# A feed-forward with the roles of weights and tokens exchanged, inside a float32 mixture-of-experts and delta-rule kernel

### What does this kernel compute?

```python
x = x + 0.5 * ffn(layernorm(x))
x = x + attention(layernorm(x))
x = x + 0.5 * ffn(layernorm(x))

def ffn(x):                                    # x: [1024, 256]
    scores = softmax(x @ gate_w.T)             # 16 experts
    combine = top 4 of scores, normalised, else 0      # [1024, 16]
    g = einsum('th,ehi->tei', x, w_gate)       # i: 176 inner columns per expert
    u = einsum('th,ehi->tei', x, w_up)
    a = silu(g) * u * combine[:, :, None]
    y = einsum('tei,eih->th', a, w_down)
    return y + (silu(x @ sw_gate) * (x @ sw_up)) @ sw_down    # shared: 352 inner columns
```

### Which lines change?

The inner columns go on the partitions. All inner columns are laid out as 25 chunks of 128 (three shared, the third with 96 columns; 11 for experts 0 to 7, 11 for experts 8 to 15; chunks cross the bounds of experts). A step is one chunk and one half of 512 tokens: 50 steps per feed-forward, 6 of them shared. In a step the weights are stationary and 512 tokens of `xT` move: two products each for gate and up into a bank of their own. ACT takes the silu of the gate bank, DVE multiplies with the up bank into `hr` (`act_of`). The result already has inner columns on its partitions, so `down` uses it as stationary, four times 128 tokens; the transposes and their copies are gone.

The combination weight is now a value per inner row and token, not per partition. After six steps `comb` is transposed (8 transposes, `turn_rows`), ACT copies it to `combT` (16x1024), SP writes it to a DRAM scratch, and for each of 44 routed steps SP reads back one row of 512 values per expert of the chunk into all partitions of that expert (128 rows in total, one or two transfers per step, 72 per feed-forward) into a ring of four buffers `ct`. DVE multiplies `hr` with `ct` (`weigh`).

Around it: POOL takes the first powers ahead of the semaphore start values and the clearing of `inv`; the 41 small transfers move from ACT's queue to SP's, behind the nine constants; the 72 row transfers of the first feed-forward stand in SP's queue ahead of `attention_sy`; the weights come in four loads instead of 18 and the down weights with them; `up` of the first step needs two quarters of the layernorm; the last chunk group is done half by half, so the last two quarters end together.

```diff
+        PARTS = ((0, SHARED), (SHARED, 14), (14, CHUNKS))
+        STEPS = [(c, b) for lo, hi in PARTS for b in range(B) for c in range(lo, hi)]
+        NS, ROUTED = len(STEPS), len(STEPS) - SHARED * B
+        TURN = 7
+        LOADS = ((0, 3), (3, 7), (7, 14), (14, CHUNKS))
...
         def sync(sy):
...
-            for g in range(3):
-                ffn_loads(sy, g)
+            for r in range(len(LOADS)):
+                ffn_loads(sy, r)
...
+            sy.wait_ge(zeroed, 1)
+            for c in range(BN):
+                for m, (w, bias) in enumerate((("Wb1", "bb1"), ("Wa1", "ba1"))):
+                    at = (2 * (c % 2) + m) * MLP
+                    sy.dma_start(w1[4 * c:4 * c + 3, c // 2, at:at + MLP], a[w]).then_inc(s_const, 16)
...
+            ffn_rows(sy, 0)
             attention_sy(sy)
...
+            ffn_rows(sy, 1)
...
+        def ffn_rows(sy, f):
+            if f:
+                sy.wait_ge(f_cm, ROUTED)
+            sy.wait_ge(ct_sb, 2 * (f + 1))
+            sy.dma_start(ct_scr, combT).then_inc(s_scr, 16)
+            sy.wait_ge(s_scr, 16 * (2 * f + 1))
+            for s in range(SHARED * B, NS):
+                c, b = STEPS[s]
+                k = s - SHARED * B
+                if k >= 4:
+                    sy.wait_ge(f_cm, f * ROUTED + k - 3)
+                for e, lo, hi in experts_of(c):
+                    sy.dma_start(ct[lo:hi, k % 4, :], ct_scr[e:e + 1, b * WIDE:(b + 1) * WIDE].to_broadcast([hi - lo, WIDE]))\
+                        .then_inc(s_cb[k % 4], 16)
...
         def ffn_te(te, f):
+            def up(s):
...
+                for j, done in ((0, f_gu), (1, f_up)):
+                    for k in range(KB):
+                        t = te.matmul(bank[pair_of(s) + j][0:w, :], gu_of(c)[:, k, j, 0:w], xT[:, k, b * WIDE:(b + 1) * WIDE],
+                                      start=(k == 0), stop=(k == KB - 1))
+                    t.then_inc(done, 1)
...
+            def down(s):
...
+                if c < SHARED:
+                    te.wait_ge(f_act, f * NS + s + 1)
+                else:
+                    te.wait_ge(f_cm, f * ROUTED + s - SHARED * B + 1)
+                for j in range(4):
+                    n = 4 * b + j
+                    m = te.matmul(bank[4 + n // 2][:, n % 2 * H:(n % 2 + 1) * H], hr[0:w, s % 4, j * P:(j + 1) * P],
+                                  wd_of(c)[0:w, :], start=False, stop=(c == CHUNKS - 1), skip_group_check=True)
                 m.then_inc(f_dn, 1)
...
+            layernorm_te(te, 2 * f, 0)
+            layernorm_te(te, 2 * f, 1)
+            logits_of(0)
+            logits_of(1)
+            for s in range(NS):
+                if s == TURN:
+                    turn_rows()
+                up(s)
...
+                if s >= 2:
+                    down(s - 2)
...
+            def act_of(s):
...
+                ve.tensor_tensor(hr[0:w, s % 4, :], bank[pair_of(s) + 1][0:w, :], sg[0:w, s % 2, :], ALU.mult).then_inc(f_act, 1)
+
+            def weigh(s):
+                k = s - SHARED * B
+                ve.wait_ge(s_cb[k % 4], 16 * rows_loaded(f, k))
+                ve.wait_ge(f_act, f * NS + s + 1)
+                ve.tensor_tensor(hr[:, s % 4, :], hr[:, s % 4, :], ct[:, k % 4, :], ALU.mult).then_inc(f_cm, 1)
...
+            for s in range(TURN, NS):
+                act_of(s)
+                weigh(s - 1)
...
         def gpsimd(ge):
+            ge.wait_ge(s_early, 16 * 3)
+            layernorm_ge(ge, 0)
             for s in every:
                 ge.sem_inc(s.sem, LEAD * s.per)
-            ge.memset(inv[:, :], 0.0).then_inc(inv_zero, 1)
-            ge.wait_ge(s_early, 16 * 3)
-            layernorm_ge(ge, 0)
+            ge.memset(inv[:, :], 0.0).then_inc(att_zero, 1)
```

More of the change, by code:

```diff
@@ L237, in program, with width, gu_of, wd_of @@
             every += pair
[L241 to L267, removed]
+        PARTS = ((0, SHARED), (SHARED, 14), (14, CHUNKS))
[3 more added lines that the diff above has]
+        LOADS = ((0, 3), (3, 7), (7, 14), (14, CHUNKS))
+        half_done = [max(s for s, (c, b) in enumerate(STEPS) if b == k) + 1 for k in range(B)]
+        def width(c):
+            return 2 * INTER - 2 * P if c == SHARED - 1 else P
+        def gu_of(c):
+            return gu2[:, c - 14, :, :, :] if c >= 14 else gu01[:, c, :, :, :]
+        def wd_of(c):
+            return wd2[:, c - 14, :] if c >= 14 else wd01[:, c, :]
+        def experts_of(c):
+            g, at = (c - SHARED) // 11, (c - SHARED) % 11 * P
+            return [(g * E // 2 + e, max(0, e * INTER - at), min(P, (e + 1) * INTER - at))
+                    for e in range(at // INTER, (at + P - 1) // INTER + 1)]
+        def pair_of(s):
+            return 2 * ((s + (s >= TURN)) % 2)
         N_W1 = 4 * BN + 9
@@ L297, in sync @@
             sy.wait_ge(*fin[1].of(NH - 1))
-            ffn_loads(sy, 0)
-            ffn_loads(sy, 1)
+            for r in range(3):
+                ffn_loads(sy, r)
             sy.wait_ge(wo_mm, TB // 2)
-            ffn_loads(sy, 2)
+            for r in range(3, len(LOADS)):
+                ffn_loads(sy, r)
+            ffn_rows(sy, 1)
             for q in range(4):
@@ L342, in logits_of @@
                 t.then_inc(logits, 1)
[L344 to L356, removed]
-                t.then_inc(f_gu, 1)
@@ L371, in down @@
[L371 to L382, removed]
-                m.then_inc(f_dn, 1)
@@ L385, in ffn_te @@
[L385 to L406, removed]
+            def free(slot):
+                if slot < 2:
+                    if f:
+                        te.wait_ge(x_up, 6 + 2 * slot)
+                elif slot - 2 == TURN:
+                    te.wait_ge(ct_sb, 2 * (f + 1))
+                else:
+                    te.wait_ge(f_act, f * NS + slot - 1 - (slot - 2 > TURN))
@@ new lines, in up @@
+            def up(s):
+                c, b = STEPS[s]
+                w = width(c)
+                for r, (lo, hi) in enumerate(LOADS):
+                    if c == lo and b == 0:
+                        te.wait_ge(s_fw[r], (f + 1) * 32)
+                if c == 0:
+                    te.wait_ge(ln_xT, 8 * f + 2 * b + 2)
+                free(s + (s >= TURN))
+                for j, done in ((0, f_gu), (1, f_up)):
[3 more added lines that the diff above has]
+                    t.then_inc(done, 1)
@@ L407, in ffn_te @@
+            down(NS - 2)
+            down(NS - 1)
             if f == 0:
@@ new lines, in ffn_se @@
+            layernorm_se(se, 2 * f, 0)
+            layernorm_se(se, 2 * f, 1)
+            for s in range(NS):
+                if s == TURN:
+                    se.wait_ge(f_gu, f * (NS + 1) + TURN + 1)
+                    for k in range(2):
+                        se.copy(combT[:, k * WIDE:(k + 1) * WIDE], bank[2 * (TURN % 2) + k][0:E, :]).then_inc(ct_sb, 1)
+                silu_of(s)
+                if s == 0:
+                    layernorm_se(se, 2 * f, 2)
+                    layernorm_se(se, 2 * f, 3)
+                if s == 1:
@@ L464, in ffn_se @@
                     se.wait_ge(router, f * ROUTER + 2)
                     se.activation(score[:, :, :], tmp[:, :, :], ACT.Exp).then_inc(router_exp, 1)
-                silu_of(i)
-                while t < turns_by(t, i - 1):
-                    copy_of(t)
-                    t += 1
-            for t in range(t, NT):
-                copy_of(t)
+                if f == 0 and s == half_done[0] + 5:
+                    layernorm_se(se, 1, 0)
+                    layernorm_se(se, 1, 1)
             if f == 0:
@@ L603, in sum_rows @@
             def sum_rows(q):
                 rows = x[:, 2 * q:2 * q + 2, :].rearrange("p a d -> p (a d)")
-                ve.wait_ge(f_dn, f * NT + ends[2, 2 * q + 1])
+                ve.wait_ge(f_dn, f * NS + half_done[q // 2])
                 ve.scalar_tensor_tensor(rows, bank[4 + q], 0.5, rows, ALU.mult, ALU.add).then_inc(x_up, 1)
-            def unit(g, n):
-                ne = GROUPS[g][1]
-                for e in range(ne):
-                    act_of(STEPS.index((g, n, e)))
-            for n in range(4):
-                unit(0, n)
-                logit_rows(n)
+            for q in range(2):
+                logit_rows(q)
@@ L616, in ffn_ve @@
+            act_of(0)
+            for q in range(2, 4):
+                logit_rows(q)
             scores()
-            unit(0, 4)
+            act_of(1)
             softmax()
             compare(0, E // 2)
-            unit(0, 5)
+            act_of(2)
             compare(E // 2, E)
-            unit(0, 6)
+            act_of(3)
             choose()
-            unit(0, 7)
+            act_of(4)
             combine()
-            for n in range(TB):
-                unit(1, n)
-            for n in range(4):
-                unit(2, n)
@@ L630, in ffn_ve @@
-            sum_rows(0)
-            if f == 0:
-                layernorm_rows(ve, 1, 0)
-            unit(2, 4)
-            if f == 0:
-                layernorm_out(ve, 1, 0)
```

(22 more changed lines are left out.)

204 lines of the change are left out of this document (94 added, 110 removed).

### What does the profiler show before the change?

One profiled execution on the slowest core, in us unless ns is written; L12 is line 12 of the kernel. 1 busy time (PEld: TensorE's weight loads), 2 busy tenths in 40 slices (PEclk: granted clock), 3 DMA queues, 4 the chain that ended last, 5 costly groups with the idle time before them and its releaser, 6 DMA issues. The chain is left out here.

```text
span 1836.0 us, 27565 instructions
## 1 busy us (share of the span) xinstructions
PE 1646.3 (90%) x9552; PEld 1309.8 (71%) x9552; DVE 1066.1 (58%) x1828; ACT 841.4 (46%) x2095; POOL 514.0 (28%) x802
## 2 busy tenths in 40 slices
PE   6999998557789989988988988998998899999999
PEld 4777776236678777877877877877787777777776
DVE  2322223347879878888887887888887312322222
ACT  2222222244555755765665665575664321322222
POOL 1000000011453454455355345345536300000000
PEclk9999999767999999999999999999999999999999
DMA  8000000000120120121121012112113235000000
GB/s 297 1 1 1 1 1 0 9 1 14 35 58 14 41 61 14 48 61 31 47 57 40 25 47 62 34 27 63 32 54 122 52 127 214 1 1 1 0 7 18
DMA packets 122041, 78.81 MB, mean 43 GB/s; under 512 B 56304, under 2 KB 110384, under 8 KB 121136
## 3 DMA queue, kind: packets, MB, share of 16 engines
q1 hardware_dynamic: 120864, 77.03, 14.0%
q10 hardware_dynamic: 1040, 0.02, 0.0%
HBM read 56.58 MB, written 20.46 MB: 42 GB/s over the span
## 5 line engine op out<-in xcount | busy, mean ns | idle before, releaser
L600 DVE SCALAR_TENSOR_TENSOR front<-proj,comb,front 128x176 f32<-128x176 f32 x288 | 115.3, 400 | 434.0 <-ACT front L444 434.0
L1070 PE MATMUL bank<-KQ,front 128*128 128x128 f32 x1792 | 250.9, 293 | 67.8 <-issue 42.5
L1070 PEld LDWEIGHTS bank<-KQ,front 128*128 128x128 f32 x1792 | 230.7, 204 | 79.7 <-issue 61.7
L444 ACT ACTIVATE front<-proj 128x176 f32<-128x176 f32 x288 | 91.5, 318 | 346.1 <-PE proj L355 345.9
L355 PE MATMUL proj<-back,xT 128*128 128x352 f32 x640 | 218.9, 465 | 4.5 <-ACT xT L436 2.8
L2262 DVE SCALAR_TENSOR_TENSOR front<-proj,pall,front 128x1022 f32<-128x1022 f32 x144 | 183.5, 1275 | 33.2 <-ACT front L1663 14.4
L959 PE MATMUL proj<-xT,wqkv 128*128 128x512 f32 x384 | 185.5, 628 | 19.3 <-DVE front L2262 15.9
L2889 POOL TENSOR_TENSOR front<-front 128x512 f32<-128x512 f32 (+6 forms) x112 | 57.6, 514 | 465.5 <-PE bank L1070 259.4
L355 PE MATMUL proj<-front,xT 128*128 128x352 f32 x512 | 172.6, 459 | 0.0
L2416 DVE TENSOR_TENSOR KQ<-KQ,front 128x1024 f32<-128x1024 f32 x112 | 152.3, 1360 | 10.1 <-PE bank L1070 8.3
L355 PEld LDWEIGHTS proj<-back,xT 128*128 128x128 f32 x640 | 114.7, 192 | 42.9 <-issue 5.4
(11 more groups left out here) (201 smaller groups left out, 3150.7 us busy)
## 6 DMA issues: line engine op xcount, KB each, us to landing
m_img<-back SPq DMA_DIRECT2D x16, 512.0 KB, 3.2
inv<-t_img SPq DMA_DIRECT2D x16, 512.0 KB, 4.2
back<-t_img SPq DMA_DIRECT2D x16, 512.0 KB, 5.0
o_scr<-obuf SPq DMA_DIRECT2D x15, 512.0 KB, 3.9
back<-in_w_gu SPq DMA_DIRECT2D x20, 352.0 KB, 9.4
wqkv<-in_wqkv SPq DMA_DIRECT2D x16, 384.0 KB, 4.7
front<-in_w_gu SPq DMA_DIRECT2D x16, 352.0 KB, 12.5
front<-o_scr SPq DMA_DIRECT2D x11, 512.0 KB, 6.9
```

What stands on the lines that cost most here:

```text
L444: se.activation(sg[:, i % 2, :], bank[i % 2][:, 0:INTER], ACT.Silu).then_inc(f_sg, 1)
L600: ve.scalar_tensor_tensor(act[:, u % 2, e * INTER:(e + 1) * INTER], bank[i % 2][:, INTER:2 * INTER], comb[:, n, at:at + 1], sg[:, i % 2, : ...
L1070: m = te.matmul(dst, suf[:, c * P:(c + 1) * P], right, start=True, stop=True)
```

### How long did it take before?

| | |
|---|---|
| median of 3 runs | 1844.44 us (1840.13 to 1847.72) |
| the profiled execution's own time | 1837.77 us |
| its span, first to last instruction | 1836.0 us |
| busy: PE, DVE, ACT, POOL | 90%, 58%, 46%, 28% |
| first feed-forward: first transposes, last down product ends | 14.2 us, 312.6 us |
| second feed-forward: the same | 1542.1 us, 1832.7 us |
| mean granted TensorE clock | 0.959 |

### What was predicted before the run?

Columns streaming through TensorE bound both feed-forwards; -39.0 - 7.4 + 1.0 + 0.6 + 1.0 = -43.8 us takes 1837.8 to 1794.0, given as 1797 with half the gap to the median added; range 1783 to 1817, outer bounds 1787 to 1819.

### Faster or slower?

The kernel now needs 2.5% less time.

The changed kernel takes 1793.87 us (median of 4 runs, 1792.98 to 1800.55), the kernel before in the same comparison 1842.29 us (4 runs, 1835.73 to 1847.72). The ratio is 0.9747, 95% interval 0.9716 to 0.9777. The profiled execution took 1792.98 us, its span is 1791.2 us (before 1836.0).

The account below looks back on a forecast made before the run.

Parts of the forecast that it names:

- The columns: PE's stream in both feed-forwards: price proportional to columns, whatever the shape; dropping 200 transposes gives -19.5 us per feed-forward.
- The first start: Start of the first feed-forward: first transposes 5.4 us earlier, 2.0 us less lost up to and in first products; -7.4 us.
- The row transfers: Rows read back for `weigh`: nothing in the steady part, the first set may come late; +1 us, bounds 0 and +11.
- The second start: Second feed-forward's start: waits for a second quarter, with half the seen slow-clock loss; +1.0 us (-0.3 to +2.6).
- the wait of the last unit: End of each feed-forward: PE's wait of about 1 us for DVE and ACT disappears; -1.0 each.
- the term that I took by it, +2.3: Second feed-forward's start: alternative term by the skill's default lower clock, +2.3 us instead of the +1.0 taken.
- The ends: Both feed-forwards' ends: last unit's wait goes, two quarters ending together cost 1.9 and 0.7; together +0.6 us (-1 to +2).
- What moved at no cost: ACT's issues on SP (counted elsewhere), POOL's start values and clearing, SP's clearing and head 0 loads: hidden, no cost.
- Rows that starve the steps: Routed steps: row reads at one DMA engine's rate, 11.4 us a set, make the time 2345 us; 7 in 100.
- SP late: First row set: 41 small transfers at 1 us each delay `combT`, PE waits some 20 us, 1817 us; 8 in 100.
- No saving by the transposes: Feed-forwards: transposes cost nothing beside other products, only the starts remain; 1836 us, no change; 2 in 100.

Follow-up runs that it names:

- the filled kernel: The changed kernel with identity products where PE sat idle at the second feed-forward's start and behind the first one's end; 1785.23 us, ratio 0.9699.
- the doubled rows: The changed kernel with each row transfer issued twice, the second time into a buffer the feed-forward doesn't use; 1798.33 us, ratio 0.9769.
- the old start: The changed kernel with POOL's semaphore values and clearing ahead of the powers and the 41 small transfers on ACT's queue; 1803.26 us, ratio 0.9791.

### Why was the prediction right?

The forecast of 1797 us came within 3.1 us of the median, and the profiled execution, for which the sum of 1794.0 was made, took 1793.0. Errors of up to 2.7 us in its small terms cancel in that, so the closeness of the total is luck. Two of its sums don't come out as stated: its bounds add to -50.3 and -26.4 us, not -50.5 and -25, and the lower end of its range, 1783, is not worked out anywhere. The result lies well inside either way. By its steps:

**The columns** (-19.5 us per feed-forward): right. The step came as 5.16 us for 5.17. From the second `up` to the last `down` the changed kernel took 261.7 us in the first feed-forward and 260.8 in the second; the priced columns of that stretch are 260.9, with 0.9 more in the first for two layernorm quarters. That the price goes by columns rested on products of 512, 352 and 256 columns, and on transposes only inside a sum; the run without transposes shows it for their 128. It does not go on below that, so "whatever the shape" was too wide: the logits products move 16 columns, and 16 records of them take 1.75 us at full rate (1513.21 to 1514.96 of the filled kernel), 0.109 us each, as much as a transpose. Whether a transpose pays for its columns or for being one record can't be told from this; both kernels have the same logits, so the forecast didn't suffer.

**The first start** (-7.4): right in size, 7.4 us by the run that undoes it in the changed kernel (6.2 us in the layout before); single executions with the same start differ by up to 1.35 us there, so the exact hit is luck. In between, the first `up` came at 15.46, not 14.3: the logits of both quarters run at half rate too, 3.60 us for 16 records where 1.90 is full rate. The losses up to the second `up` were nonetheless as worked out, 5.5 us for 5.3 (12.4 us from the first transposes, less 6.9 of work at full rate: 16 transposes 1.7, logits 1.75, `up` 3.44). The timeline of the changed kernel shows the chain as the prediction had it, POOL 0.1 us later than forecast, on `gate_w`'s landing:

```profile
7.31 1.50 POOL L684 TENSOR_TENSOR rstd<-rstd,mhalf 128x2 f32<-128x2 f32 x2 [6.87 <-DMA gate_w<-in_gate_w]
8.92 1.09 PE L366 MATMUL bank<-ident,KQ 128*128 128x128 f32 x4 [8.92 <-DVE KQ L552]
12.03 3.60 PE L375 MATMUL bank<-gate_w,xT 128*128 128x16 f32 x16 [0.30 <-ACT xT L465]
15.46 5.18 PE L400 MATMUL proj<-xT,back 128*128 128x512 f32 x8
...
21.35 1.88 PE L400 MATMUL gates<-xT,back 128*128 128x512 f32 x4
```

**The row transfers** (+1, bounds 0 and +11): 0, the lower bound. The timeline of the changed kernel at the first set:

```profile
48.96 0.43 SPq L310 DMA_DIRECT2D alog<-in_A_log  x1
55.79 0.60 PE L408 MATMUL gates<-ident,comb 128*16 128x128 f32 x4
57.94 0.33 SPq L337 DMA_DIRECT2D ct_scr<-front  x1
64.05 0.69 DVE L622 TENSOR_TENSOR front<-front 128x512 f32<-128x512 f32 x1 [3.01 <-DMA front<-ct_scr]
```

SP had the last of the 41 issues behind it at 49.4 us, not 56: they began at 35.8 and took 0.33 us on average instead of 0.43. `weigh` ended at 64.74, and `down` began at 65.26, straight behind the eight records of `up`: DVE waited 3.0 us, PE not at all, with 0.5 us to spare; the doubled rows cost about 1 us here.

**The second start** (+1.0, bounds -0.3 and +2.6): this step failed in its size. In the kernel before, the stream closes up at this row:

```profile
1548.30 1.45 PE L355 MATMUL proj<-back,xT 128*128 128x352 f32 x4 [0.94 <-DVE front L600]
```

From the first transposes to there it was 6.23 us, with 4.0 of work, and is now 12.79 (to the second `up`, 1526.33) with 6.9: 5.9 us lost instead of 2.2, so +3.7, outside its bounds. (The same stretch took 12.34 us with the old start and 13.93 with the rows twice.) With it and the 1.0 forecast for the wait of the last unit, the second feed-forward's 17.0 is accounted for: 19.5 - 3.7 + 1.0 = 16.8. I had reasoned that the row at 1542.07 still ran at full speed and took half of the price seen in the earlier trace rows. The changed kernel waits twice here, 2.06 and 1.33 us, with 0.5 us of work between, and was at half rate from its first transposes until well into `up`. All three profiled executions with this second wait (the changed kernel, the old start, the rows twice) show a first `up` of 5.48 to 6.62 us; the four that start with one quarter show it at full rate, 1.42 us for four records of 352. The Trainium skill, "TensorE: Matmul & The Clock Gate", Part 1, calls the lower level the default that activity has to release; the term that I took by it, +2.3, was nearer than mine. The trace agrees with its direction: the granted clock is 0.61 behind the two waits, and 1.00 in the filled kernel, where products stand in their place. What I left out is that all of the logits, and not the first `up` alone, would run in that state.

**The ends** (+0.6): the two quarters that end together cost 1.7 us in the first feed-forward (5.68 to 7.40 from the last `down` to the attention's first product), and the last stretch of the program 0.8, near the 1.9 and 0.7 forecast. The wait of the last unit before, put at 1.0 each, is gone: `down` ends as one stream of 24 records (above). What the first feed-forward gained beyond columns and start is 29.6 - 19.5 - 7.4 = 2.7 us. Put at 1.0, this wait leaves 1.7; two waits of 0.62 us for layernorm quarters before (at 261.95 and 294.09 us), which the new stream doesn't have, make 1.2 of it, and 0.5 stays open. That part is argued from the rows and was not tried.

**What moved at no cost** did: `inv` is cleared at 20.05 us by an idle POOL, and SP began the attention's transfers at 264.17, 19 us before the last `down`.

**The rivals.** Rows that starve the steps: out; 3.3 us for a set lies far from the 11.4 of that case, and twice the rows cost no step. SP late: out at 49.4 us. Long issues do occur: one (`eye`) held SP from 18.79 to 34.65 us, and why is not shown. The 41 small ones came behind it and took 0.33 us each. No saving by the transposes: out by the run without them.

### What carries over to other kernels?

Where TensorE's stream bounds a stage, count the columns of every product and transpose in it: here float32 products of 128 to 512 columns cost 0.84 to 0.86 ns per column (those of 16 columns as much as 128), so an exchange of roles that makes transposes needless is worth their columns and no more. An edit on one engine's queue may gain nothing until the next engine in the chain is free as well: try them together and one by one. Where the bounding engine idles before a stage, price the work that follows at half rate too, or keep the engine busy with spare products through the wait: it was worth 6 to 9 us here.

### What was unexpected?

- The same wait of 2.06 us before the second feed-forward's first transposes left the four transposes at full rate (0.63 us) in six of the seven profiled executions that have it, and at half rate (1.09) in the changed kernel's alone. So a wait of this length does not tell by itself what follows. All three executions with a second wait soon after it (1.33 to 1.79 us) ran their first `up` largely at the lower clock; which difference to the other four decides, no run shows.
- At the program's start products ran at half rate for some 10 us while the granted clock read 1.00 (8 to 20 us of the changed kernel: 1.00). The cause stays open.
- 128 copies of one row of 2 KB in DRAM landed as quickly as 256 KB of plain rows: 3.3 us to 3.5.
- The untouched attention, from its first product to the second feed-forward's first transposes, took 1220.2 to 1234.1 us over the eight profiled executions. Differences of a few us between the spans of single executions say nothing; those above are taken inside one feed-forward, and the slow products of a start still make them differ by up to 1.4 us.
